# Deformable convolution with two taps instead of one interpolated by matrix products

## The chip, the cores and the metric

The kernel runs on one core of a Trainium2 chip. A core has five engines that run side by side and order themselves by semaphores: TensorE (PE, matrix products; PEld is its weight loads), VectorE (DVE), ScalarE (ACT), GpSimd (POOL) and SyncE (SP, which only starts transfers). The metric is the device time of one execution in microseconds (us). The kernel before takes 2863.0 us (median of 3 runs, 2862.13 to 2863.54).

## The reference

Four convolution-like layers follow each other on a tensor of 16 batches, 64 channels and 32 x 32 pixels. Layers 0, 2 and 3 are the same in both kernels. The change is in layer 1, a deformable 3 x 3 convolution. Per batch:

- a plain 3 x 3 convolution of the normalised input gives 27 maps: for each of the 9 taps an offset in y, an offset in x and a gate;
- for tap k and each pixel, a position is the pixel plus the tap's place plus the offset, and the input is read there by bilinear interpolation of four neighbours, zero outside the image;
- the value is multiplied by a gate (2 x sigmoid) and by the tap's 64 x 64 weight, and the nine taps are summed:

```
y0 = jnp.floor(py); x0 = jnp.floor(px); wy = py - y0; wx = px - x0
corners = [(y0i, x0i, (1 - wy) * (1 - wx)), (y0i, x0i + 1, (1 - wy) * wx),
           (y0i + 1, x0i, wy * (1 - wx)), (y0i + 1, x0i + 1, wy * wx)]
...
return jnp.einsum('bckhw,ock->bohw', val, w.reshape(Co, -1, K))
```

All data is fp32.

## The kernel before

Layer 1 first multiplies the input of a batch by the weights of all nine taps ("z", 12 products, `multiply`), and then interpolates. It does so in two ways. Eight taps are **fetched**: z is written to a table in DRAM, and GpSimd gathers, for each of eight tiles of 128 pixels and each fetched tap, one table row of four neighbours per pixel (`indirect_dma_start`, L448); VectorE weighs the gathered rows and sums them (L668 to L678, "the tree"). One tap is **dense** (`DENSE = 1`, the kernel's ninth tap): its interpolation is a matrix product of z with a matrix of weights, pixels by pixels. That matrix is made in `BLOCKS` = 8 pieces of 128 source pixels by 1024 target pixels, called shares. A weight is the product of two hats, max(0, 1 - |position - row|) and max(0, 1 - |position - column|), and of the gate.

How the hats come about before:

- TensorE spreads the tap's row position and gate over 64 partitions (`spread_rows`, L731) and its column position over all 128 (`spread_columns`, L745): products with a column of the identity, repeated. They land in PSUM, `p_wide`.
- ScalarE makes the row hat and the opened gate on 64 x 512 (`row_hats`, L516 to L519) and the column hat on 128 x 1024 (`column_hats`, L525, L527), each as Abs and then Relu.
- VectorE joins gate and row hat once (L640). TensorE then expands these gated rows for each share with a 0/1 matrix `row_of` (`expand`, L759), into `p_wide` and `p_conv` in turn, and VectorE multiplies the expansion by the column hat (L651), which gives a share. TensorE multiplies the share by z and adds it to `p_y` (`gather_share`, L768).

The batches are pipelined: while batch b is interpolated, the work that leads to batch b+1 is done. It is normalised input (`pads`, L476 to L479, ScalarE), convolution (`convolve`, L699 and L701, TensorE), its copies (`take_conv`, L496 and L498, ScalarE), positions (`place`, VectorE, ahead of tile 3), the 12 z products (L709) with their copies (`take_z`, L506, ScalarE), and the table's transfers (`prep`, SP). GpSimd starts the gathers of b+1 when its positions and its whole table are there and the tile's buffer is free.

Each engine has one written order, in its `main`. On TensorE a batch is: spread rows, turn the last batch's sum, convolve b+1, spread columns, all 12 z products of b+1, then two expansions, and share by share a product and the next expansion. On ScalarE it is: row hats, pads, copies of the convolution, column hats, all 12 copies of z, gate. On VectorE `main` sets the shares between the steps of the tiles; share number 8t/7 must be done by tile t. `close` (L631) adds `p_y` to the result one tile into the next batch.

Of the kernel before, what the change touches and what calls it, by code (L numbers as in the profile page):

```python
# [7 lines left out]
ALU = mybir.AluOpType  # L8
# [5 lines left out]
P = 128  # L14
# [4 lines left out]
DENSE = 1  # L19
# [296 lines left out]
def layer1(nc, xt, d, row_stats, tables, gs, ident, gnmat):  # L316
# [6 lines left out]
    XY, BLOCKS, GS = 2 * FETCHED, 8, 2  # L323
    ROWS = slice(0, 2 * DENSE * LANE)
    SPREADS, TAKES, HATS, PRODUCTS = 1 + DENSE, 2 + DENSE, 1 + DENSE, BLOCKS * DENSE
# [4 lines left out]
    with ExitStack() as ctx:  # L330
# [30 lines left out]
        minus_place = sb("minus_place", [P, 1]); row_of = sb("row_of", [P, BLOCKS, P])  # L361
        rowhat = sb("rowhat", [P, HALF]); opening = sb("opening", [P, HALF]); gated_rows = sb("gated_rows", [P, HALF])
        colhat = [sb(f"colhat{a}", [P, 2, HALF]) for a in range(DENSE)]
        share = [sb(f"share{n}", [P, 2, HALF]) for n in range(GS)]
# [4 lines left out]
        area = [p_wide, p_conv]  # L369
# [11 lines left out]
        spread_out = sem("spread_out"); spread_taken = sem("spread_taken"); hat_ready = sem("hat_ready"); rows_gated = sem("rows_gated")  # L381
        rows_spread = sem("rows_spread"); share_ready = sem("share_ready"); share_used = sem("share_used"); place_known = sem("place_known")
# [16 lines left out]
        def _(sp):  # L399
# [4 lines left out]
            for name, tile in (("wconv", wconv), ("wz", wz), ("base", base), ("obias", obias),  # L404
                               ("place_of", place_of), ("minus_place", minus_place), ("row_of", row_of)):
                sp.dma_start(tile[:], d[name][:]).then_inc(consts_in, 16)
# [49 lines left out]
        def _(act):  # L456
# [43 lines left out]
            def take_z(b, u):  # L500
                if not known(b):
                    act.wait_ge(table_out[u], b * (8 * PIECES) if u == 0 else (b - 1) * (8 * PIECES))
                for i in range(JS * CHUNKS):
# [8 lines left out]
            def row_hats(b):  # L512
                act.wait_ge(spread_out, b * SPREADS + 1)
                if not (known(b) and b == 0):
                    act.wait_ge(rows_gated, b)
                nc.scalar.activation(rowhat[ROWS], p_wide[ROWS, 0], ACT.Abs, bias=minus_place[ROWS]).then_inc(spread_taken, 1)  # L516
                nc.scalar.activation(opening[ROWS], p_wide[ROWS, 1], ACT.Sigmoid).then_inc(spread_taken, 1)
                act.wait_ge(spread_taken, b * TAKES + 1)
                nc.scalar.activation(rowhat[ROWS], rowhat[ROWS], ACT.Relu, bias=1.0, scale=-1.0).then_inc(hat_ready, 1)  # L519

            def column_hats(b, a):
                act.wait_ge(spread_out, b * SPREADS + (a + 2))
                if not (known(b) and b == 0):
                    act.wait_ge(share_ready, b * PRODUCTS + (BLOCKS * (a + 1) - PRODUCTS))
                nc.scalar.activation(colhat[a][:], area[a % 2][:], ACT.Abs, bias=minus_place[:]).then_inc(spread_taken, 1)  # L525
                act.wait_ge(spread_taken, b * TAKES + (a + 3))
                nc.scalar.activation(colhat[a][:], colhat[a][:], ACT.Relu, bias=1.0, scale=-1.0).then_inc(hat_ready, 1)  # L527

            def main(b, u, left):
                row_hats(b)  # L530
# [3 lines left out]
                column_hats(b, 0)  # L534
                if left:
                    take_z(b + 1, 1 - u)
                for a in range(1, DENSE):
                    column_hats(b, a)
                if left:
                    open_gates(b + 1)  # L540

# [4 lines left out]
            take_z(0, 0)  # L546
            join_groups_scalar(nc, act, B - FIRST, gn_rest, gs, 4)
            open_gates(0)
            act.wait_ge(norm_done, 2)
# [3 lines left out]
        def _(dve):  # L553
# [81 lines left out]
            def gate_rows(b):  # L635
# [982 lines left out]
```

## Time and profile before

| what | value |
|---|---|
| median of three runs | 2863.0 us |
| the profiled execution's own time | 2865.66 us |
| its span in the trace | 2863.9 us |
| mean granted TensorE clock over the span | 0.777 of full |
| first gather of layer 1 | 455.8 us |
| last gather of layer 1 | 1768.1 us |

Layer 1 is the stretch from about 390 us to 1780 us, and its steady part repeats 14 times with one period per batch. Times in the trace are counted from the span's start. PEclk or "granted clock" is the TensorE clock as a share of 2.4 GHz; it has two levels, 0.50 and 1.00. An idle time "<-X" was ended by X.

### The profile page before, as it was taken

The page shows a single profiled execution, that of the slowest core. Times are in us where ns is not written, and L with a number is a line of the kernel's source. Part 1 is how long each engine was busy: PE and PEld are TensorE (multiplying, and loading weights), DVE is VectorE, ACT ScalarE, POOL GpSimd, SP SyncE. Part 2 cuts the span into 40 slices and gives each one's busy share as a digit, 9 for nine tenths or more (in the row PEclk, how much of TensorE's full clock was granted, in tenths as well). Part 3 has the DMA queues.
Part 4 walks back from the last instruction along what each step waited for, and adds up shares of the span by engine and source line. Part 5 has one row for each costly group of instructions (what it writes and reads, how often), then busy time and mean ns, then how long its engine had stood idle before and what let it go on. Part 6 is the DMA issues. An engine that isn't in the chain of part 4 may idle for free. (4 is left out here: it accounts for less than half of the span.)

```text
span 2863.9 us, 35638 instructions
## 1 busy us (share of the span) xinstructions
PE 1983.7 (69%) x13396; PEld 1026.7 (36%) x13396; DVE 1995.1 (70%) x1895; ACT 921.9 (32%) x1206; POOL 1502.7 (52%) x1222
## 2 busy tenths in 40 slices
PE   3656655566666666566666664637899888988998
PEld 2445532112222222122222221533555555555555
DVE  4222233676666677766666777788999999999995
ACT  2111133112222221212222110545455445544550
POOL 2000004777777777777777775153454455445542
PEclk9787776566666666656665565788999999999999
DMA  9999956355555445555544553241232222222221
GB/s 369 405 430 429 429 218 175 97 162 162 161 160 149 138 140 159 160 162 161 160 141 135 151 163 116 89 112 25 79 80 59 59 87 70 59 73 76 67 56 59
DMA packets 304105, 442.83 MB, mean 155 GB/s; under 512 B 167004, under 2 KB 249948, under 8 KB 288048
## 3 DMA queue, kind: packets, MB, share of 16 engines
q1 hardware_dynamic: 249648, 289.52, 29.5%
q0 software_dynamic: 54400, 152.53, 19.3%
q8 instruction: 37, 0.61, 0.1%
q14 instruction: 20, 0.16, 0.0%
HBM read 364.96 MB, written 76.89 MB: 154 GB/s over the span
## 5 line engine op out<-in xcount | busy, mean ns | idle before, releaser
L448 POOL DMA_INDIRECT gath<-table,idx x1024 | 1001.6, 978 | 374.1 <-issue 309.2
L768 PE MATMUL p_y<-share,zt 128*64 128x512 f32 x512 | 240.3, 1036 | 354.2 <-DVE share L651 353.3
L668 DVE TENSOR_TENSOR gath<-gath,p_stat 128x2048 f32<-128x2048 f32 x128 | 291.2, 2275 | 89.0 <-DMA gath<-table,idx 89.0
L651 DVE TENSOR_TENSOR share<-p_wide,colhat 128x1024 f32<-128x1024 f32 x64 | 77.6, 1213 | 290.1 <-PE p_wide L759 290.1
L1400 PE MATMUL p_state<-xt,tri_early 128*128 128x512 f32 x512 | 235.3, 603 | 28.7 <-DVE prod L1283 28.7
L1166 POOL TENSOR_TENSOR gated<-gated,outw_early 128x512 f32<-128x512 f32 x64 | 136.9, 2140 | 209.5 <-ACT gated L1228 209.5
L291 PE MATMUL acc<-ring,win_a 128*32 128x128 f32 x3072 | 133.9, 341 | 148.8 <-DMA ring<-in_w 126.5
L768 PEld LDWEIGHTS p_y<-share,zt 128*64 128x64 f32 x512 | 36.4, 197 | 534.9 <-DVE share L651 528.1
L1283 DVE TENSOR_TENSOR prod<-p_state,query 128x2048 f32<-128x2048 f32 x80 | 182.1, 2276 | 59.5 <-PE p_state L1410 59.5
L709 PE MATMUL p_z<-wz,pairs 128*128 128x384 f32 x384 | 173.3, 602 | 42.9 <-ACT zt L506 42.9
L516 ACT ACTIVATE rowhat<-p_wide,minus_place 64x512 f32<-64x512 f32 x16 | 10.9, 682 | 564.7 <-PE p_wide L731 564.7
L1425 PE MATMUL p_sum<-ident,prod 128*128 128x128 f32 x1280 | 158.8, 278 | 22.9 <-DVE prod L1283 22.9
L1425 PEld LDWEIGHTS p_sum<-ident,prod 128*128 128x128 f32 x1280 | 139.9, 142 | 86.4 <-issue 63.9
L291 PEld LDWEIGHTS acc<-ring,win_a 128*32 128x32 f32 x3072 | 107.4, 137 | 169.9 <-DMA ring<-in_w 142.1
L240 DVE COPY win_a<-xh 64x1632 f32 (+1 forms) x32 | 32.1, 1004 | 195.1 <-PE acc L296 194.5
L1308 DVE TENSOR_TENSOR prod<-hidw,y 128x2048 f32<-128x2048 f32 x64 | 159.5, 2534 | 3.1 <-DMA hidw<-in_hidw 2.6
L1150 POOL TENSOR_TENSOR query<-query,expo 128x2048 f32<-128x2048 f32 x15 | 68.3, 4551 | 174.6 <-DVE expo L1256 174.6
L1444 PE MATMUL p_sum<-ident,prod 128*128 128x128 f32 x1024 | 127.2, 278 | 44.9 <-DVE prod L1308 44.9
L673 DVE TENSOR_TENSOR gath<-gath 128x1024 f32<-128x1024 f32 x128 | 155.9, 1218 | 0.5
L433 POOL MEMSET parts<- 128x768 f32 x1 | 0.7, 737 | 294.8 <-POOLq L106 294.8
L1267 DVE TENSOR_TENSOR xt<-key,value 128x2048 f32<-128x2048 f32 x64 | 148.0, 2353 | 2.8 <-DMA value<-in_inb_value 1.1
L699 PE MATMUL p_conv<-sides,wconv 128*128 128x512 f32 x64 | 66.3, 1140 | 112.5 <-ACT pairs L479 112.5
(261 smaller groups left out, 3918.7 us busy)
## 6 DMA issues: line engine op xcount, KB each, us to landing
ring<-in_w SPq DMA_DIRECT2D x64, 2304.0 KB, 19.4
hidw<-in_hidw SPq DMA_DIRECT2D x34, 1024.0 KB, 5.1
table<-zt SPq DMA_DIRECT2D x256, 128.0 KB
table<-zt SPq DMA_DIRECT2D x512, 64.0 KB
gath<-table,idx POOLq DMA_INDIRECT x1024, 3.6
value<-in_inb_value POOLq DMA_DIRECT2D x16, 1024.0 KB, 7.9
xt<-in_x SPq DMA_DIRECT2D x4, 1024.0 KB, 8.0
resid<-xt SPq DMA_DIRECT2D x32, 128.0 KB, 2.4
```

Of the source, the lines that this page charges most:

```text
L291: nc.tensor.matmul(acc[u][g * QUAD:(g + 1) * QUAD, h, q], pair.rearrange("p j b -> p (j b)"), wt[:, g, 4 * h + m], start=(q == 0 and m == ...
L448: nc.gpsimd.indirect_dma_start(out=gath[:, t % SLOTS, k].rearrange("p n c -> p (n c)"), out_offset=None, in_=tables[u], in_offset=bass.Ind ...
L668: tt(g, g, w, ALU.mult).then_inc(weighted, 1)
L673: tt(g[:, :, 0], g[:, :, 0], g[:, :, 1], ALU.add).then_inc(halved, 1)
L709: nc.tensor.matmul(p_z[i % ZS][:], pairs[u][:, 4 * J:4 * J + 4].rearrange("p j w -> p (j w)"), wz[:, m * WIDE:(m + 1) * WIDE], start=True, ...
L768: last = nc.tensor.matmul(p_y[h * C:(h + 1) * C], zt[u][:, j // 2, FETCHED + a, j % 2], share[n % GS][:, h], start=(n == 0), stop=False)
L1166: tt(gated[:, a], gated[:, a], outw[:, a], ALU.mult).then_inc(gated_ready, 1)
L1267: tt(kv[:, j], key[:], value[:, j:j + 1].to_broadcast([P, A, HALF]), ALU.mult).then_inc(kv_ready, 1)
L1283: tt(prod[(u + n) % 2][:], p_state[:], query[u][:], ALU.mult).then_inc(queried, 1)
L1308: tt(prod[(u + TERMS + a) % 2][:], hidw[HOME[a]][:], y[:], ALU.mult).then_inc(hid_scaled, 1)
L1400: nc.tensor.matmul(p_state[:, i], tri[:], term(j, i), start=True, stop=False)
L1425: last = nc.tensor.matmul(p_sum[r][:, k * P:(k + 1) * P], prod[r][:, i, k * P:(k + 1) * P], ident[:], start=(i == 0), stop=(i == A - 1), i ...
```

## The change

`DENSE` becomes 2: seven taps are fetched, two are dense, so there are 56 gathers and 16 shares in a batch. The expansion on TensorE, with `row_of` and `gated_rows`, is gone. TensorE now spreads each of a dense tap's three maps (row position, gate, column position) over all 128 partitions (`spread`, three for each tap, six in a batch), always into `p_wide`. ScalarE copies the row position to SBUF (`rowpos`), opens the gate, and makes the column hat (`take_spread`); then it makes the row hat of every share itself, an Abs with the bias `minus_row[:, j]` and a Relu, straight into the share's buffer (`row_hats`). VectorE folds the gate into the column hat once for each tap (`gate_columns`) and multiplies each share in place. There are four share buffers (`SS`) in place of two.

The orders are rewritten too. The 12 z products of the next batch, their copies and the spreads go in pieces of three between the shares, tile by tile; the spreads of the first dense tap of b+1 are done in batch b.

```
-DENSE = 1
+DENSE = 2
...
+    PRODUCTS = BLOCKS * DENSE
+    UPTO = [PRODUCTS * t // (NT - 1) for t in range(NT)]
+    ROW, GATE, COLUMN = range(3)
...
+            def take_spread(b, a, i):
+                s, c = b * 6 + 3 * a + i, 2 * b + a
+                act.wait_ge(spread_out, s + 1)
+                if i == ROW:
+                    nc.scalar.activation(rowpos[a][:], p_wide[:], ACT.Copy).then_inc(spread_taken, 1)
+                elif i == GATE:
+                    if not (known(b) and c == 0):
+                        act.wait_ge(columns_gated, c)
+                    nc.scalar.activation(opening[:], p_wide[:], ACT.Sigmoid).then_inc(spread_taken, 1)
+                else:
...
+                    nc.scalar.activation(colhat[a][:], p_wide[:], ACT.Abs, bias=minus_place[:]).then_inc(spread_taken, 1)
+                    act.wait_ge(spread_taken, s + 1)
+                    nc.scalar.activation(colhat[a][:], colhat[a][:], ACT.Relu, bias=1.0, scale=-1.0).then_inc(column_ready, 1)
+
+            def row_hats(b, some):
+                for n in some:
+                    a, j = n // BLOCKS, n % BLOCKS
+                    if not (known(b) and b == 0 and n < SS):
+                        act.wait_ge(share_used, b * PRODUCTS + (n + 1 - SS))
...
+                    nc.scalar.activation(part, rowpos[a][:], ACT.Abs, bias=minus_row[:, j:j + 1]).then_inc(row_near, 1)
+                    act.wait_ge(row_near, b * PRODUCTS + (n + 1))
+                    nc.scalar.activation(part, part, ACT.Relu, bias=1.0, scale=-1.0).then_inc(row_ready, 1)
...
             def main(b, u, left):
-                row_hats(b)
+                row_hats(b, (0, 1))
                 if left:
                     pads(b + 1, 1 - u)
                     take_conv(b + 1)
...
+                row_hats(b, (2,))
+                if left:
+                    take_z(b + 1, 1 - u, range(0, 3))
+                take_spread(b, 1, ROW)
+                row_hats(b, (3, 4))
+                if left:
+                    take_z(b + 1, 1 - u, range(3, 6))
+                take_spread(b, 1, GATE)
+                row_hats(b, (5, 6))
+                if left:
+                    take_z(b + 1, 1 - u, range(6, 9))
+                take_spread(b, 1, COLUMN)
+                row_hats(b, (7, 8))
+                if left:
+                    take_z(b + 1, 1 - u, range(9, 12))
+                    take_spread(b + 1, 0, ROW)
+                row_hats(b, (9, 10, 11))
+                if left:
+                    take_spread(b + 1, 0, GATE)
+                row_hats(b, (12, 13))
+                if left:
+                    take_spread(b + 1, 0, COLUMN)
                     open_gates(b + 1)
+                row_hats(b, (14, 15))
...
+            def gate_columns(b, a):
+                dve.wait_ge(column_ready, 2 * b + (a + 1))
+                nc.vector.scalar_tensor_tensor(out=colhat[a][:], in0=opening[:], scalar=2.0, in1=colhat[a][:],
+                                               op0=ALU.mult, op1=ALU.mult).then_inc(columns_gated, 1)
...
-                    tt(share[n % GS][:], area[n % 2][:], colhat[a][:], ALU.mult).then_inc(share_ready, 1)
+                    tt(share[n % SS][:], share[n % SS][:], colhat[a][:], ALU.mult).then_inc(share_ready, 1)
...
-                    upto = PRODUCTS * t // (NT - 1)
+                    upto = UPTO[t]
...
+            def spread(b, u, a, i):
+                s, k = b * 6 + 3 * a + i, FETCHED + a
+                if not (known(b) and s == 0):
+                    pe.wait_ge(spread_taken, s)
...
             def main(b, u, left):
-                spread_rows(b, u)
                 if not (known(b) and b == 0):
                     turn_result(b - 1, 1 - u)
                 if left:
                     convolve(b + 1, 1 - u)
...
+                gather_shares(b, u, 1)
+                if left:
+                    multiply(b + 1, 1 - u, range(0, 3))
+                spread(b, u, 1, ROW)
+                gather_shares(b, u, 2)
+                if left:
+                    multiply(b + 1, 1 - u, range(3, 6))
+                spread(b, u, 1, GATE)
+                gather_shares(b, u, 3)
...
+                gather_shares(b, u, 7)
```

`gather_shares(b, u, t)` multiplies the shares from `UPTO[t-1]` up to `UPTO[t]`; `UPTO` is 0, 2, 4, 6, 9, 11, 13, 16.

On TensorE, in the middle of a batch in the loop, the kernel before has the z products in one run (ten more of them stand where the first "..." is), and then the expansions and the shares' products; `[waits x]` names the semaphore that a row waits for:

```order
L745 MATMUL p_wide<-fold_1,ident 128x4x32 x7
L708 REGISTER_ALU
L709 MATMUL p_z_1<-wz,pairs_1 128x384 [waits z_taken_1] x2
...
L754 REGISTER_ALU [waits rows_gated_1]
L759 MATMUL p_wide<-gated_rows,row_of 128x512 [waits spread_taken_1]
...
L759 MATMUL p_conv<-gated_rows,row_of 128x512 [waits spread_taken_1]
...
L766 REGISTER_ALU [waits y_added_1]
L768 MATMUL p_y<-share_1,zt_1 64x512 [waits share_ready_1]
```

In the changed kernel the same engine has, between the spread of the second tap's row position and that of its gate (L754 both times; a second share's product and two more z products are left out):

```order
L754 MATMUL p_wide<-fold_1,ident 128x4x32 x7
L763 REGISTER_ALU
L765 MATMUL p_y<-share_1,zt_1 64x512 [waits share_ready_1]
L765 MATMUL p_y<-share_1,zt_1 64x512
...
L733 REGISTER_ALU
L734 MATMUL p_z_1<-wz,pairs_1 128x384 [waits z_taken_1]
...
L754 MATMUL p_wide<-fold_1,ident 128x4x32 [waits spread_taken_1]
```

The z products and the next spread now stand behind products that wait for a share.

On ScalarE, at the same place in the changed kernel (L508 is the copy of z, L522 the opened gate, L538 and L540 the two halves of a row hat):

```order
L508 ACTIVATE zt_1<-p_z_1 128x384 [waits z_done_1]
L516 REGISTER_ALU
L521 REGISTER_ALU [waits spread_out_1]
L522 ACTIVATE opening<-p_wide 128x1024 [waits columns_gated_1]
L538 ACTIVATE share_1<-rowpos_1,minus_row 128x1024 [waits share_used_1]
L539 REGISTER_ALU
L540 ACTIVATE share_1<-share_1 128x1024 [waits row_near_1]
```

In the kernel before, ScalarE has no work between a column hat and the next batch's row hat but the z copies and one gate:

```order
L525 ACTIVATE colhat_1<-p_wide,minus_place 128x1024 [waits share_ready_1]
L526 REGISTER_ALU
L527 ACTIVATE colhat_1<-colhat_1 128x1024 [waits spread_taken_1]
L505 REGISTER_ALU [waits table_out1_1]
L506 ACTIVATE zt_1<-p_z_1 128x384 [waits z_done_1]
```

Row hats, which come after a wait for a spread, have been put into ScalarE's order between the copies of z.

## Rows read from the trace of the kernel before

**Rows 1.** Source view of the gather line L448.
```profile
L448 POOL DMA_INDIRECT gath<-table,idx x1024: 942/946/2006, 455.8 to 1768.1; - x171
issue: 309.2, 1015
DMA table<-zt: 64.3, 7
```

**Rows 2.** The page's part 5, VectorE's share line: busy, mean ns, idle before.
```profile
L651 DVE TENSOR_TENSOR share<-p_wide,colhat 128x1024 f32<-128x1024 f32 x64 | 77.6, 1213 | 290.1 <-PE p_wide L759 290.1
```

**Rows 3.** Windows view: span, length, PE, PEld, DVE, ACT, POOL busy, PEclk, DMA, GB/s.
```profile
435.70:437.64 1.94, 1.94 (x33) 1.67 (x32) 0.59 (x3) 1.60 (x3) 0.00 (x0) 1.00 0.26 56
1094.00:1176.00 82.00, 53.75 (x148) 18.87 (x148) 56.03 (x64) 20.02 (x38) 62.40 (x65) 0.62 0.56 156
1134.80:1146.90 12.10, 12.10 (x25) 5.88 (x26) 3.71 (x4) 3.79 (x10) 9.05 (x11) 0.50 0.34 105
1150.60:1153.70 3.10, 3.09 (x5) 1.80 (x6) 0.00 (x0) 0.95 (x3) 2.49 (x3) 0.50 0.36 106
1153.80:1161.40 7.60, 7.60 (x24) 2.77 (x22) 0.64 (x1) 4.18 (x9) 5.77 (x7) 1.00 0.93 234
1167.50:1172.20 4.70, 3.93 (x8) 0.80 (x8) 4.56 (x7) 0.00 (x0) 3.48 (x5) 0.50 0.97 247
```

**Rows 4.** Timeline of VectorE, one batch: start, us, engine, line, idle before.
```profile
1092.63 2.28 DVE L668 TENSOR_TENSOR gath<-gath,p_stat 128x2048 f32<-128x2048 f32 x1
1094.83 1.22 DVE L651 TENSOR_TENSOR share<-p_wide,colhat 128x1024 f32<-128x1024 f32 x1
...
1160.76 1.23 DVE L651 TENSOR_TENSOR share<-p_wide,colhat 128x1024 f32<-128x1024 f32 x1 [21.46 <-PE p_wide L759]
```

**Rows 5.** Timeline of ScalarE, the same batch.
```profile
1128.80 0.79 ACT L476 ACTIVATE sides<-xt,gn_shift,gn_scale 64x496 f32 x1
...
1133.33 1.21 ACT L479 ACTIVATE pairs<-xt,gn_shift,gn_scale 64x256 f32 x2
1142.88 1.53 ACT L498 ACTIVATE parts<-p_conv 32x224 f32<-32x224 f32 x4 [8.34 <-PE p_conv L701]
...
1147.97 1.11 ACT L525 ACTIVATE colhat<-p_wide,minus_place 128x1024 f32<-128x1024 f32 x1
1149.12 1.06 ACT L527 ACTIVATE colhat<-colhat 128x1024 f32<-128x1024 f32 x1
1150.08 0.85 ACT L506 ACTIVATE zt<-p_z 128x384 f32<-128x384 f32 x2
1152.29 0.49 ACT L506 ACTIVATE zt<-p_z 128x384 f32<-128x384 f32 x1 [1.36 <-PE p_z L709]
1153.57 0.49 ACT L506 ACTIVATE zt<-p_z 128x384 f32<-128x384 f32 x1 [0.79 <-PE p_z L709]
1154.40 0.49 ACT L506 ACTIVATE zt<-p_z 128x384 f32<-128x384 f32 x1 [0.34 <-PE p_z L709]
...
1159.54 0.49 ACT L506 ACTIVATE zt<-p_z 128x384 f32<-128x384 f32 x1 [0.17 <-PE p_z L709]
```

**Rows 6.** Timeline of TensorE (each product of 512 columns shows as two instructions).
```profile
435.70 1.94 PE L731 MATMUL p_wide<-fold,ident 128*32 128x128 f32 x32
...
1096.10 1.97 PE L768 MATMUL p_y<-share,zt 128*64 128x512 f32 x4 [6.61 <-DVE share L651]
1098.00 2.08 PE L759 MATMUL p_wide<-gated_rows,row_of 32*128 32x512 f32 x4
...
1134.77 2.07 PE L699 MATMUL p_conv<-sides,wconv 128*128 128x512 f32 x2 [7.02 <-ACT pairs L479]
...
1142.78 3.78 PE L745 MATMUL p_wide<-fold,ident 128*128 128x128 f32 x16
...
1150.61 8.90 PE L709 MATMUL p_z<-wz,pairs 128*128 128x384 f32 x20 [2.50 <-ACT zt L506]
...
1162.04 1.08 PE L768 MATMUL p_y<-share,zt 128*64 128x512 f32 x4 [0.63 <-DVE share L651]
```

More of the change, by code:

```diff
@@ L360, in layer1 @@
         idx = [sb(f"idx{u}", [P, NT, FETCHED], I32) for u in range(2)]
-        minus_place = sb("minus_place", [P, 1]); row_of = sb("row_of", [P, BLOCKS, P])
-        rowhat = sb("rowhat", [P, HALF]); opening = sb("opening", [P, HALF]); gated_rows = sb("gated_rows", [P, HALF])
+        minus_place = sb("minus_place", [P, 1]); minus_row = sb("minus_row", [P, BLOCKS])
+        opening = sb("opening", [P, 2, HALF])
+        rowpos = [sb(f"rowpos{a}", [P, 2, HALF]) for a in range(DENSE)]
         colhat = [sb(f"colhat{a}", [P, 2, HALF]) for a in range(DENSE)]
-        share = [sb(f"share{n}", [P, 2, HALF]) for n in range(GS)]
+        share = [sb(f"share{n}", [P, 2, HALF]) for n in range(SS)]
         p_conv = pb("p_conv", [P, 2, HALF])
@@ L498, in take_conv, with take_z @@
                             nc.scalar.activation(dst, src, ACT.Copy).then_inc(conv_taken, 1)
-            def take_z(b, u):
-                if not known(b):
+            def take_z(b, u, chunks):
+                if not known(b) and chunks[0] == 0:
                     act.wait_ge(table_out[u], b * (8 * PIECES) if u == 0 else (b - 1) * (8 * PIECES))
-                for i in range(JS * CHUNKS):
+                for i in chunks:
                     J, m = i // CHUNKS, i % CHUNKS
@@ L510, in open_gates @@
                 nc.scalar.activation(gate[:], off[:, :, 18:18 + FETCHED], ACT.Sigmoid).then_inc(gate_ready, 1)
[L512 to L527, printed above, removed]
+            def take_spread(b, a, i):
[8 more added lines that the diff above has]
+                else:
+                    if not (known(b) and b == 0):
+                        act.wait_ge(share_ready, b * PRODUCTS + (BLOCKS * (a + 1) - PRODUCTS))
+                    nc.scalar.activation(colhat[a][:], p_wide[:], ACT.Abs, bias=minus_place[:]).then_inc(spread_taken, 1)
+                    act.wait_ge(spread_taken, s + 1)
+                    nc.scalar.activation(colhat[a][:], colhat[a][:], ACT.Relu, bias=1.0, scale=-1.0).then_inc(column_ready, 1)
@@ L545, in _ @@
             take_conv(0)
-            take_z(0, 0)
+            take_z(0, 0, range(JS * CHUNKS))
             join_groups_scalar(nc, act, B - FIRST, gn_rest, gs, 4)
             open_gates(0)
+            for i in range(3):
+                take_spread(0, 0, i)
             act.wait_ge(norm_done, 2)
@@ L695, in convolve @@
                     pe.wait_ge(conv_taken, b * COPIES)
-                    if not (known(b) and b == 1):
-                        pe.wait_ge(share_ready, b * PRODUCTS - PRODUCTS)
                 for q in range(2):
@@ L792, in _ @@
             join_groups_tensor(nc, pe, gnmat[:], gn_rest["mv"][:, :, 0], B - FIRST, gn_rest, gs, 4)
+            for i in range(3):
+                spread(0, 0, 0, i)
             over_batches(pe, main)
@@ L1562, in layouts @@
     a["minus_place"] = -(p % W).astype(np.float32)[:, None]
[L1563 to L1564 removed]
+    block = np.arange(8)
+    a["minus_row"] = -(8 * (block // 2)[None, :] + 2 * (p // W)[:, None] + (block % 2)[None, :]).astype(np.float32)
     band = np.zeros((P, 4, 3, P), np.float32)
```

114 lines of the change are left out of this document (35 added, 79 removed).

## The prediction

> **What bounds the kernel now.** Only layer 1 changes, so its stages are read first. The source view of the gather line [rows 1] gives its period: from the first gather at 455.8 us to the end of the last (1768.1 + 0.95) are 1313 us for 16 batches, 82.1 us a batch, or 1.28 us for each of 64 gathers. One gather is busy 0.946 us, and the usual gap is 309.2 / 1015 = 0.30 us in which GpSimd waits for nothing. Its only other large wait, 64.3 us for the table in seven gaps, lies almost all ahead of the first gather. The windows view of one period [rows 3] shows every other engine below it: of 82 us TensorE is busy 53.75, VectorE 56.03, ScalarE 20.02, at a mean granted clock of 0.62. VectorE's timeline shows the slack in one piece: ahead of a batch's first share it waits 21.46 us [rows 4], 290.1 us in all [rows 2], for TensorE's expansion, which stands behind convolution and twelve z products. It then catches up with the gathers. So the stream of gathers sets the period before, and the other engines' order is hidden under it.
>
> **The change, first as busy time.** GpSimd issues 56 gathers instead of 64: 56 x 1.28 = 71.8 us a batch. VectorE loses an eighth of its work on tiles and one joining of gate and row, and gains eight shares of 1.22 us and two gatings of about 1.2 us: some 62 us. ScalarE gains 16 row hats and the larger takes of six spreads: 20 + 16 x 2.1 + 4 x 1.1 + 2 x 2.1, less 4 for the hats that go, about 58 us. No sum of busy time reaches 82. That would be a gain of 10 us a batch, if the gathers stayed the bound.
>
> **The order, which I think decides.** In the changed kernel, ScalarE makes a row hat only after it has taken the spread written ahead of it; TensorE makes that spread only after three z products and the products of the shares before; and those shares need the last row hats. The four share buffers don't loosen this, because the waits are in the written order of two engines. So a batch is a ring, and I add it up from spread to spread. The terms, at the slow clock (0.50, 1.2 GHz) and at the full one (1.00, 2.4 GHz):
>
> - Copy or Sigmoid of a spread: 1.1 us, from ScalarE's Abs on 128x1024 out of PSUM [rows 5]. A hat, until VectorE can use it: 1147.97 to 1149.12 + 1.06, 2.2; until ScalarE goes on, 2.1. From SBUF both halves could take 1.06, so 2.1 is the lower bound.
> - A share, until TensorE starts on it: 1094.83 to 1096.10 [rows 4, 6], 1.3; until VectorE goes on, 1.2. Gating a column hat has no row; other VectorE instructions of that size take 1.22 [rows 2], and I take 1.2. Weighing a tile: 2.28 x 7/8 = 2.0.
> - A share's product: 1.9 slow (1096.10 to 1098.00), 1.1 full (1162.04) [rows 6]. A z product: 1.28 slow (1152.29 to 1153.57), 0.73 full (1154.40 to 1159.54 for seven) [rows 5].
> - A spread: 3.8 slow (1142.78) [rows 6]. At the full clock this shape has no row; 32 narrower products of as many columns take 1.94 (435.70, at 1.00 [rows 3]). Bounds are 1.9 and 3.8; I take 1.9.
> - Normalised input: 1128.80 to 1133.33 + 1.21, 5.7 us. Convolution: 1134.77 to 1142.88, 8.1 slow; 4.05 if it ran wholly at the full clock. Its copies: 1142.88 to 1147.97, 5.1 [rows 5, 6].
>
> Which clock? Rows 3 show 12.1 us of convolution and spread at 0.50 throughout. The z products that begin after 2.5 us of idle (1150.61) [rows 6] are at 0.50 until 1153.7 and at 1.00 to 1161.4; after the later pause the shares' products are at 0.50 again (1167.5 to 1172.2). In the ring TensorE idles 4.6 us or more in each leg (1.1 + 2.2 + 1.3) and is then busy for up to 9.5. So I take the convolution, a leg's share product and two of its three z products at the slow clock, the third and the spread at the full one, and in legs without z products half the spread (2.85).
>
> - Legs 1 and 2 (row position to gate, gate to column, second tap): copy 1.1, hat 2.2, share 1.3, then product 1.9, z 2 x 1.28 + 0.73, spread 1.9: 11.7 each.
> - Leg 3 (column to the next batch's row position): column hat 2.1, row hat 2.2, share 1.2, gating 1.2, share 1.3, then the same 7.1: 15.1.
> - Leg 4: copy 1.1, hat 2.2, share 1.2, weighing 2.0, share 1.3, product 1.9, spread 2.85: 12.55.
> - Leg 5: 4.6 + 1.9 + 2.85 = 9.35.
> - Leg 6 (last spread, over the batch's end, to the first of the next): column hat 2.1, gate 0.3, four row hats 8.4, input 5.7 and 0.2 to TensorE, convolution 8.1, its copies 5.1, a row hat 2.1, a copy of z 0.5, a z product 0.73, spread 1.9: 35.1.
>
> The sum is 23.4 + 15.1 + 12.55 + 9.35 + 35.1 = 95.5 us, against 82.1 before. All at the slow clock it is 107.2 (14.15 twice, 17.55, 13.5, 10.3, 37.6), all at the full one 82.3 (9.8 twice, 13.2, 10.8, 7.6, 31.1). GpSimd's 71.8 lie under any of these. What hid the ring's pieces before was the gathers' cover: the convolution and z chain was off the path, and VectorE's 21 us stall was paid out of slack. That cover is gone, and the waits of three engines follow one another instead.
>
> The smaller edits: `row_of` (512 KB) is no longer loaded, but the first convolution also waited for ScalarE's input, so nothing; the table's transfers shrink by an eighth, off the path, since the copies of z now end only at leg 3.
>
> Fifteen periods differ by 13.4, +201 us; the last batch has no next batch to prepare and eight gathers fewer, at most 82.1 - 71.8 = 10 less: +191. The profiled execution took 2865.7, so 3057; the median of the runs lies 2.7 lower: **3054 us**.
>
> The Trainium skill's page "Perfetto Trace Analysis" (Matmul Optimizations) holds that matmuls should be issued back to back in batches because the engine scales its power with use. That speaks against cutting the run of twelve z products into threes; this trace agrees, for it is in that run that the clock rises [rows 3]. If the rule decided everything, the ring would be at the slow sum, 107.2, which is the third rival.
>
> **The rivals.**
>
> *The gathers stay the bound: faster.* If the engines ran ahead of one another through the buffers, the period would be 71.8: 2863 - 16 x 10.3 = 2700. For it: the busy sums above. Against it: the written orders, in which each hat stands behind a spread. The point from which it decides is a ring of under 82.1 us; by my terms TensorE must not lose the full clock anywhere in it. This is also what a rule would give: the skill's page "Perfetto Trace Analysis" (Identifying the Most-Contended Engine) takes the engine of highest occupancy for the bottleneck; in rows 3 that is GpSimd with 62.40, so the trace agrees as far as the kernel before goes.
>
> *The ring at the full clock: no change to speak of.* If TensorE's denser work kept it at 1.00, 82.3 a batch: 2863 + 15 x 0.2 - 10 = 2856. Against it: the idle stretches of every leg.
>
> *The ring at the slow clock: slower still.* 107.2: 15 x 25.1 - 10 = +367, 3230. For it: 0.62 mean before; against it, stretches of z products and spreads with little between them, which gained the full clock in rows 3.
>
> **How the numbers follow.** The mixed ring 0.84, gathers bound 0.06, full clock 0.04, slow clock 0.06. Within the mixed ring the period lies between about 88.5 (one leg in two keeps its clock) and 101 (spreads gain little from the full clock: 3.8 in place of 1.9 adds 5.7 to legs 1 to 3 and 1.9 to the others, 103): 15 x 6.5 - 10 = +87 and 15 x 19.1 - 10 = +277. The range is 2950 to 3140; it leaves out the three rivals but for their edges, and a few hundredths of the mixed ring. About 0.2% (6 us) is what can be told from no change: faster 0.08 (the first rival and half of the second), the same 0.01, slower 0.91.
>
> **What would show it.** Right: a period of some 95 us; GpSimd idle about 20 us a batch, waiting for the table; VectorE's shares waiting for ScalarE's row hats in most tiles in place of one long stall; ScalarE waiting for spreads and TensorE for shares, a few us each, several times a batch; a mean granted clock of about 0.7, with z products at both levels. The legs can be read one by one between the spreads. Wrong: gathers 1.25 us apart through whole batches (first rival), or a clock that stays at one level. A leg much shorter than its sum would mean that a product or a hat doesn't wait where I say it does.

## The result, and the profile after

The changed kernel takes **3055.55 us** (median of four runs, 3052.79 to 3055.97) against 2863.27 for the kernel before beside it (2862.13 to 2867.23): a ratio of 1.067, with an interval of 1.065 to 1.069. The forecast was 3054. The profiled execution took 3055.97, with a span of 3054.1, so it is 190.3 us longer than the one of before (2865.66).

Nearly all of it lies in layer 1: VectorE's last sum of that layer starts at 1967.62 us, and at 1778.39 before, 189.2 us earlier. This is the source view of the gather line of the kernel after, the answer to [rows 1]. Its first row names the instructions, the others what ended GpSimd's idle time ahead of them (us, times):

```profile
L450 POOL DMA_INDIRECT gath<-table,idx x896: 942/947/1964, 455.6 to 1955.2; - x180
...
issue: 275.1, 855
DMA table<-zt: 243.4, 15
```

GpSimd's timeline at the starts of two batches (start, length, and in brackets the idle time before and what ended it):

```profile
1107.21 1.50 POOL L450 DMA_INDIRECT gath<-table,idx  x1 [13.93 <-DMA table<-zt]
...
1202.75 1.53 POOL L450 DMA_INDIRECT gath<-table,idx  x1 [13.88 <-DMA table<-zt]
```

From 1107.21 to 1202.75 a batch takes 95.54 us. GpSimd now waits 13.9 us in each for the table of the next batch, which it hardly did before. The windows view of that batch answers to the second row of [rows 3] (busy us of TensorE, its weight loads, VectorE, ScalarE and GpSimd, then the granted clock); three short stretches stand behind it:

```profile
1107.21:1202.75 95.54, 60.18 (x196) 26.88 (x196) 63.73 (x73) 58.19 (x74) 64.52 (x56) 0.73 0.41 115
1138.78:1146.86 8.08, 8.08 (x10) 2.06 (x12) 7.76 (x9) 0.00 (x0) 6.31 (x6) 0.50 0.30 95
1191.30:1193.90 2.60, 2.60 (x5) 1.30 (x4) 0.00 (x0) 0.98 (x2) 0.00 (x0) 0.50 0.00 0
1194.00:1195.90 1.90, 1.90 (x17) 1.75 (x15) 0.00 (x0) 0.49 (x1) 0.00 (x0) 1.00 0.13 32
```

No engine is busy for even 65 of 95.5 us: nothing is full, and everything waits. Who waits for whom is seen in the groups of the page's part 5 (busy, mean ns, idle before, what ended it), the first of which answers to [rows 2]:

```profile
L679 DVE TENSOR_TENSOR share<-share,colhat 128x1024 f32<-128x1024 f32 x256 | 313.1, 1224 | 458.6 <-ACT share L540 454.8
L765 PE MATMUL p_y<-share,zt 128*64 128x512 f32 x1024 | 397.3, 873 | 440.9 <-DVE share L679 440.9
```

VectorE's one long stall for TensorE is gone. In its place it waits 458.6 us ahead of its shares (28.7 a batch), 454.8 of them for ScalarE's row hats, and TensorE waits 440.9 us for VectorE's shares. ScalarE in turn waits for TensorE's spreads: its timeline, in which the seven takes of a spread bound the six legs of the prediction (L518 takes a row position, L522 a gate, L526 a column position):

```profile
1100.42 1.02 ACT L518 ACTIVATE rowpos<-p_wide 128x1024 f32<-128x1024 f32 x1 [1.29 <-PE p_wide L754]
...
1113.07 1.02 ACT L522 ACTIVATE opening<-p_wide 128x1024 f32<-128x1024 f32 x1 [5.25 <-PE p_wide L754]
...
1122.14 1.11 ACT L526 ACTIVATE colhat<-p_wide,minus_place 128x1024 f32<-128x1024 f32 x1 [3.79 <-PE p_wide L754]
...
1157.53 1.02 ACT L518 ACTIVATE rowpos<-p_wide 128x1024 f32<-128x1024 f32 x1 [1.29 <-PE p_wide L754]
...
1168.80 1.02 ACT L522 ACTIVATE opening<-p_wide 128x1024 f32<-128x1024 f32 x1 [1.38 <-PE p_wide L754]
...
1179.94 1.11 ACT L526 ACTIVATE colhat<-p_wide,minus_place 128x1024 f32<-128x1024 f32 x1 [1.29 <-PE p_wide L754]
...
1196.00 1.02 ACT L518 ACTIVATE rowpos<-p_wide 128x1024 f32<-128x1024 f32 x1 [1.29 <-PE p_wide L754]
```

Read from take to take, the legs are 12.65 (leg 4), 9.07 (leg 5), 35.39 (leg 6), 11.27 (leg 1), 11.14 (leg 2) and 16.06 (leg 3): 95.58 together.

One thing is new and not in the prediction. The mean gather rose from 978 to 1156 ns. GpSimd's timeline and VectorE's at the same time show where:

```profile
1115.25 0.95 POOL L450 DMA_INDIRECT gath<-table,idx  x1 [0.30 <-issue]
1116.50 1.79 POOL L450 DMA_INDIRECT gath<-table,idx  x1 [0.30 <-issue]
```

```profile
1116.25 1.23 DVE L679 TENSOR_TENSOR share<-share,colhat 128x1024 f32<-128x1024 f32 x1 [2.69 <-ACT share L540]
```

The gather that begins 0.25 us into a share product lasts 1.79 us, the one ahead of it 0.95. So the runs had two questions: is it the order that costs 13.4 us a batch, or the longer gathers and the added work; and was the kernel before bound by its gathers at all?

### The profile page after: what moved, and what is told of

It reads as the page before. It is cut to its first block and busy times, and to the rows that moved or that the text cites. A ratio compares the mean times of both kernels' runs of the same rounds, so it can differ in the third digit from the quotient of the medians.

```text
span 3054.1 us, 38323 instructions
## 1 busy us (share of the span) xinstructions
PE 2100.3 (69%) x14164; PEld 1161.8 (38%) x14164; DVE 2105.3 (69%) x2039; ACT 1533.2 (50%) x1766; POOL 1537.7 (50%) x1094
## 5 line engine op out<-in xcount | busy, mean ns | idle before, releaser
L450 POOL DMA_INDIRECT gath<-table,idx x896 | 1035.8, 1156 | 526.4 <-issue 275.1
L765 PE MATMUL p_y<-share,zt 128*64 128x512 f32 x1024 | 397.3, 873 | 440.9 <-DVE share L679 440.9
L679 DVE TENSOR_TENSOR share<-share,colhat 128x1024 f32<-128x1024 f32 x256 | 313.1, 1224 | 458.6 <-ACT share L540 454.8
L538 ACT ACTIVATE share<-rowpos,minus_row 128x1024 f32<-128x1024 f32 x256 | 290.5, 1135 | 1.8 <-PE p_y L765 1.4
L695 DVE TENSOR_TENSOR gath<-gath,p_stat 128x1792 f32<-128x1792 f32 x128 | 257.8, 2014 | 35.6 <-DMA gath<-table,idx 33.8
L540 ACT ACTIVATE share<-share 128x1024 f32<-128x1024 f32 x256 | 270.5, 1057 | 8.2
L1410 PE MATMUL p_state<-xt,tri_early 128*128 128x512 f32 x512 | 235.3, 602 | 28.7 <-DVE prod L1293 28.7
L754 PEld LDWEIGHTS p_wide<-fold,ident 128*128 128x128 f32 x1536 | 228.3, 230 | 69.0 <-issue 58.0
L754 PE MATMUL p_wide<-fold,ident 128*128 128x128 f32 x1536 | 233.1, 316 | 2.2 <-ACT opening L522 1.1
L508 ACT ACTIVATE zt<-p_z 128x384 f32<-128x384 f32 x192 | 92.5, 490 | 222.2 <-PE p_z L734 221.9
L1435 PE MATMUL p_sum<-ident,prod 128*128 128x128 f32 x1280 | 158.9, 278 | 22.8 <-DVE prod L1293 22.8
L734 PEld LDWEIGHTS p_z<-wz,pairs 128*128 128x128 f32 x384 | 93.4, 266 | 201.8 <-issue 114.7
```

The source lines that it names most:

```text
L450: nc.gpsimd.indirect_dma_start(out=gath[:, t % SLOTS, k].rearrange("p n c -> p (n c)"), out_offset=None, in_=tables[u], in_offset=bass.Ind ...
L538: nc.scalar.activation(part, rowpos[a][:], ACT.Abs, bias=minus_row[:, j:j + 1]).then_inc(row_near, 1)
L540: nc.scalar.activation(part, part, ACT.Relu, bias=1.0, scale=-1.0).then_inc(row_ready, 1)
L679: tt(share[n % SS][:], share[n % SS][:], colhat[a][:], ALU.mult).then_inc(share_ready, 1)
L695: tt(g, g, w, ALU.mult).then_inc(weighted, 1)
L734: nc.tensor.matmul(p_z[i % ZS][:], pairs[u][:, 4 * J:4 * J + 4].rearrange("p j w -> p (j w)"), wz[:, m * WIDE:(m + 1) * WIDE], start=True, ...
```

## The experiments

**1. The order of TensorE alone.** Each spread, with the z products ahead of it, is written ahead of the share products that it stood behind; the other places are changed alike:

```diff
...
                 if left:
                     multiply(b + 1, 1 - u, range(3, 6))
                 spread(b, u, 1, GATE)
-                gather_shares(b, u, 3)
+                gather_shares(b, u, 2)
                 if left:
                     multiply(b + 1, 1 - u, range(6, 9))
                 spread(b, u, 1, COLUMN)
-                gather_shares(b, u, 4)
+                gather_shares(b, u, 3)
...
```

> The changed kernel with one edit: on TensorE each spread is written ahead of the share products that it stood behind, so spread, then shares, instead of shares, then spread. All instructions, buffers and ScalarE's and VectorE's orders stay. Theory 1 (the ring of written orders sets 95.5 us a batch): with the products of the shares out of the ring a leg loses the share's 1.3 us and the product's 1.9 us, some 15 to 20 us over six legs, and GpSimd becomes the bound: 56 gathers of 1.156 + 0.30 us are 81.5 us a batch, so 3055 - 15 x 14 = 2845, at most 2865; GpSimd no longer waits for the table. Theory 2 (the load sets the time: longer gathers and ScalarE's and VectorE's added work, in whatever order): 3055, within 10 us. Theory 3 (four share buffers are too few): 3055 or slower, since the products of the shares, which free the buffers, come later.

Measured: 2888.95 us, 1.0085 of the kernel before (1.0071 to 1.0098), 167 us less than the changed kernel. The source view of its gathers, whose last row here names who waited for them, and behind it their group in part 5:

```profile
L450 POOL DMA_INDIRECT gath<-table,idx x896: 942/947/1912, 454.9 to 1789.7; - x180
...
DMA table<-zt: 60.8, 1
...
DVE gath L695: 323.9, 113
```

```profile
L450 POOL DMA_INDIRECT gath<-table,idx x896 | 1063.0, 1186 | 333.6 <-issue 272.7
```

GpSimd waits for a table once, ahead of its first gather, and VectorE waits for gathers 113 times. The written order did set the 95.5. The gathers that come to the front are worth 56 x (1.186 + 0.304) = 83.4 us a batch, 2 more than the estimate. That is some 29 of the 44 us by which the expected 2845 was missed (24 above the range); most of the rest is the first batch, which takes 79.6 us in the changed kernel, and so had no 14 us to give. The same four buffers served, so they were not what held the ring.

**2. The operand of the share product in PSUM, order as in the changed kernel.**

```diff
-                    tt(share[n % SS][:], share[n % SS][:], colhat[a][:], ALU.mult).then_inc(share_ready, 1)
+                    tt(share[n % SS][:].rearrange("p h x -> p (h x)").rearrange("p (f x) -> p f x", f=4), share[n % SS][:].rearrange("p h x -> p (h x)").rearrange("p (f x) -> p f x", f=4),
+                       p_stat[:, 0:256].rearrange("p (o x) -> p o x", o=1).to_broadcast([P, 4, 256]), ALU.mult).then_inc(share_ready, 1)
```

> The changed kernel, with the share product on VectorE reading as its second operand 256 values per partition of a PSUM tile, repeated four times, in place of the gated column hat in SBUF (so the weights of the two interpolated taps are not those of the reference). Same size, same order, same waits. Theory of contention: a gather beside a VectorE instruction with both operands in SBUF lasts longer; beside one with an operand in PSUM it doesn't. Then the mean gather falls from 1156 ns to about 1000, and the gathers over 1.0 us from 361 of 896 to some 150 (those beside the gating and the sums of the trees). Theory 1 (ring): the period stays at 95.5 and the time at 3055, within 10 us, and GpSimd's wait for the table grows from 13.9 to about 22 us a batch. Theory 2 (the longer gathers are part of what sets the time): 56 x 0.15 = 8 us a batch, so 2925 to 2935. If the gathers stay at 1156 ns, it isn't the operand's memory that stretches them.

Measured: 3049.04 us, 1.064 of before (1.063 to 1.066). Part 5:

```profile
L450 POOL DMA_INDIRECT gath<-table,idx x896 | 897.9, 1002 | 652.5 <-DMA table<-zt 359.0
```

The gathers are short again, 1002 ns, and nothing is gained but 6.5 us: of the 138 us that GpSimd saves (1035.8 were its busy time), 126 come back as idle time, most of it for the table (359.0 in place of 243.4). From the second batch's first gather to the last batch's a batch takes 95.55 us in the mean, and 95.47 in the changed kernel. The longer gathers are real and are no part of the 95.5.

**3. The kernel before with seven gathers a tile in place of eight.**

```diff
-                    for k in range(FETCHED):
+                    for k in range(FETCHED if known(b) and b == 0 else FETCHED - 1):
...
```

VectorE's wait for the gathers of a tile is lowered to match.

> The kernel before, without the gather of the eighth fetched tap from the second batch on (VectorE weighs and sums what stood in the buffer). Nothing else changes. If the stream of gathers set the period of the kernel before: 56 x 1.28 = 71.8 us a batch, 15 batches at 10.3 less: 2863 - 154 = 2709; 2700 to 2730. If another chain stood close behind it (VectorE's busy 56 us plus its 21.5 us stall are 77.5): 2863 - 15 x 4.6 = 2794 at best. If the gathers were not the bound: 2863.

Measured: 2853.3 us, 0.996 of before (0.994 to 0.997): 12.8 us, where the prediction's reading of the kernel before would have 154. First GpSimd's timeline at the starts of two batches, then TensorE's between two of VectorE's runs of shares, then VectorE's first share:

```profile
1102.23 0.94 POOL L448 DMA_INDIRECT gath<-table,idx  x1 [11.08 <-DMA table<-zt]
...
1184.38 0.94 POOL L448 DMA_INDIRECT gath<-table,idx  x1 [9.31 <-DVE yt L678]
```

```profile
1124.47 1.98 PE L768 MATMUL p_y<-share,zt 128*64 128x512 f32 x4 [1.36 <-DVE share L651]
1126.38 3.09 PE L731 MATMUL p_wide<-fold,ident 128*32 128x128 f32 x32
...
1137.08 2.07 PE L699 MATMUL p_conv<-sides,wconv 128*128 128x512 f32 x2 [7.02 <-ACT pairs L479]
...
1152.92 8.90 PE L709 MATMUL p_z<-wz,pairs 128*128 128x384 f32 x20 [2.50 <-ACT zt L506]
1161.75 1.13 PE L759 MATMUL p_wide<-gated_rows,row_of 32*128 32x512 f32 x4
```

```profile
1163.08 1.22 DVE L651 TENSOR_TENSOR share<-p_wide,colhat 128x1024 f32<-128x1024 f32 x1 [22.20 <-PE p_wide L759]
```

The period stays: 82.15 us in this batch (1102.23 to 1184.38), 81.2 in the mean of the 14 from the second batch on, against 81.8 before. The eighth of its work that GpSimd lost is now almost all idle time. So the kernel before had a ring too: the last share product (1124.47), the spread of the rows, the input, the convolution, the z products, the first expansion (1161.75, 37.3 us later), and then eight shares among VectorE's tiles for the rest, in which VectorE waits for nothing (1163.08 to 1211). The stall of 22.20 us was not paid out of slack.

**4. That ring made shorter.** The twelve z products move behind the first three share products, four behind each, with seven gathers (first run) and with all eight (second).

```diff
-                if left:
-                    multiply(b + 1, 1 - u, range(JS * CHUNKS))
...
                     if n + 2 < PRODUCTS:
                         expand(b, n + 2)
+                    if left and n < CHUNKS:
+                        multiply(b + 1, 1 - u, range(n * JS, n * JS + JS))
```

> The kernel before without its eighth gather from the second batch on (2853), and besides the twelve z products moved: four of them behind each of the first three share products on TensorE, in place of all twelve ahead of the first expansion. Theory R (the kernel before was held by two things at 82 us at once, the gathers and a ring: last share, spread of the rows, input, convolution, z products, expansion, eight shares among VectorE's tiles): the ring loses the z products' 9.3 us (1150.6 to 1159.9 in the trace of before), so some 9 us a batch: 2853 - 15 x 9 = 2718; 2715 to 2760. Theory V (VectorE's tile work or the table's transfers hold it): 2853, within 10 us.

> The kernel before with all its gathers, and the twelve z products moved behind the first three share products, four behind each, as in the run that had an eighth of the gathers left out. Two limits stood at 82 us by the runs so far; this takes one away and leaves the other. If the stream of 64 gathers at 0.98 + 0.30 us is a limit of its own, the period stays at 82 us and the time within 15 us of the kernel before (2845 to 2870), with GpSimd no longer waiting for a table and VectorE now waiting for gathers. If the gathers had not been a limit at all, the time falls as far as in that run, to about 2760.

Measured: 2758.14 us with seven gathers (0.960 of before, 0.959 to 0.962), and 2899.37 with eight (1.011, 1.008 to 1.014). GpSimd's timeline at two starts of a batch and VectorE's at the first share, of the run with seven, then the gathers' group of the run with eight:

```profile
1139.26 0.94 POOL L448 DMA_INDIRECT gath<-table,idx  x1 [3.44 <-DMA table<-zt]
...
1213.54 0.94 POOL L448 DMA_INDIRECT gath<-table,idx  x1 [3.10 <-DMA table<-zt]
```

```profile
1171.60 1.23 DVE L651 TENSOR_TENSOR share<-p_wide,colhat 128x1024 f32<-128x1024 f32 x1 [10.04 <-PE p_wide L759]
```

```profile
L448 POOL DMA_INDIRECT gath<-table,idx x1024 | 1039.2, 1015 | 373.6 <-issue 309.2
```

With seven, the period falls to 74.3 us (74.6 in the mean of 14), and VectorE's stall from 22.20 to 10.04: theory R, at the slow end of its range. The ring gave 6.6 us a batch where 9 were expected; at 74.6 the gathers (56 of 993 ns and their gaps, about 73 us) are close behind it again, and VectorE waits for them 53 times. With eight, the gathers alone hold the time, as one of the two answers had it, but the size was missed: 64 x (1.015 + 0.302) = 84.3 us a batch, over the 82.1 of before, because the mean gather grew from 978 to 1015 ns. GpSimd's and VectorE's timelines show where: of the gathers that begin under VectorE's first addition of a tile (L673, both operands in SBUF) 96 of 124 last over 1.05 us here, and 44 of 118 in the kernel before; that is nearly all of the growth. So both limits stood at 82 us, and taking away either alone gains next to nothing.

**5. The changed kernel with one instruction for a row hat in place of two.**

```diff
-                    nc.scalar.activation(part, rowpos[a][:], ACT.Abs, bias=minus_row[:, j:j + 1]).then_inc(row_near, 1)
-                    act.wait_ge(row_near, b * PRODUCTS + (n + 1))
-                    nc.scalar.activation(part, part, ACT.Relu, bias=1.0, scale=-1.0).then_inc(row_ready, 1)
+                    nc.scalar.activation(part, rowpos[a][:], ACT.Relu, bias=1.0, scale=-1.0).then_inc(row_ready, 1)
```

> The changed kernel with the Abs left out of each row hat, so that a hat is one ScalarE instruction and not two (the hats are then not those of the reference). The order is that of the changed kernel. Theory 1 (ring): each of legs 1 to 5 holds one row hat, leg 6 holds five, so 10 x 1.135 = 11.4 us leave a ring of 95.6, and 84.2 a batch are left, just above the 83 us of the gathers: 3055 - 15 x 11.4 = 2884; 2880 to 2910. Theory 2 (only the other engines' load counts, ScalarE is busy half the time and is off the path): 3055, within 10 us.

Measured: 2878.32 us (1.004 of before, 1.002 to 1.005), 6 below the number of theory 1 and 2 below its range. ScalarE's takes again, from one row position of the next batch to the next:

```profile
1104.41 1.02 ACT L518 ACTIVATE rowpos<-p_wide 128x1024 f32<-128x1024 f32 x1 [1.29 <-PE p_wide L752]
...
1122.28 1.11 ACT L526 ACTIVATE colhat<-p_wide,minus_place 128x1024 f32<-128x1024 f32 x1 [3.55 <-PE p_wide L752]
...
1151.77 1.02 ACT L518 ACTIVATE rowpos<-p_wide 128x1024 f32<-128x1024 f32 x1 [1.29 <-PE p_wide L752]
...
1186.65 1.02 ACT L518 ACTIVATE rowpos<-p_wide 128x1024 f32<-128x1024 f32 x1 [1.29 <-PE p_wide L752]
```

The period is 82.24 us here (1104.41 to 1186.65; 82.65 in the mean of 14), and leg 6, which holds five hats, falls from 35.39 to 29.49: 5.9 for 5 x 1.135 = 5.7. So ScalarE, busy for only 61% of a batch of the changed kernel, is on the path. Hat by hat the saving is seen only in part: legs 1 and 4 lose 1.2 us each, legs 3 and 5 2.4 and 2.6, and leg 2 nothing, 13.3 in all where 11.4 were expected. What shifts between those four legs was not taken apart.

**6. The reordered kernel (1) with its share products' operand in PSUM, as in (2).**

> The reordered kernel (each spread ahead of the share products) with the share product's second operand read from a PSUM tile, 256 values repeated, in place of the gated column hat (so the weights of the interpolated taps are not those of the reference). Theory A (gathers bound the reordered kernel): the mean gather falls to 1.00 us; then the next limit shows, and that is what is open: if the ring with the convolution in it still takes about 82 us (the order of legs 1 to 5 shortened, leg 6 not), 2825 to 2860 and GpSimd waits for the table some 10 us a batch; if that ring is well under 80 us, 2720 to 2760. Theory B (contention has no part): 2889.

Measured: 2825.33 us (0.984 of before, 0.983 to 0.986), the first of the two answers, at the edge of its range. The gathers' source view has "DMA table<-zt: 147.1, 14" where (1) had 60.8 once. GpSimd's timeline at the starts of two batches:

```profile
1406.86 0.94 POOL L450 DMA_INDIRECT gath<-table,idx  x1 [8.37 <-DMA table<-zt]
...
1488.70 0.94 POOL L450 DMA_INDIRECT gath<-table,idx  x1 [8.32 <-DMA table<-zt]
```

With gathers of 1013 ns GpSimd waits 8.3 us in each, and the ring of the reordered kernel shows: 81.84 us. It does so from the fifth batch on; the first four take 73.5 to 78.7 us, so the mean is lower, (1725.3 - 453.9) / 16 = 79.5.

**7. Input, convolution and copies one batch ahead, on (1).** What is added here falls away at its old place, and the first and last batches are written out to match; the core is:

```diff
                     take_spread(b + 1, 0, ROW)
+                if left == 2:
+                    pads(b + 2, u)
...
                 row_hats(b, (14, 15))
+                if left == 2:
+                    take_conv(b + 2)
...
                 gather_shares(b, u, 6)
+                if left == 2:
+                    convolve(b + 2, u)
                 gather_shares(b, u, 7)
```

> The reordered kernel of the run before it (each spread ahead of the share products), and besides the normalised input, the convolution and its copies are made one batch ahead: the input on ScalarE behind the take of the next batch's row position, the convolution on TensorE ahead of the last share products, its copies on ScalarE behind a batch's last row hats. The long leg 6 (35.4 us) loses input, convolution and copies, some 19 us. Theory A (the reordered kernel is bound by the stream of its gathers, which VectorE's share products stretch: 56 x (1.18 + 0.30) = 83 us a batch): no gain on 2889, 2880 to 2895, and VectorE still waits for gathers. Theory B (it is still bound by a ring of written orders, now of about 83 us, and the full GpSimd is chance): about 10 us a batch less, 2889 - 150 = 2740.

Measured: 2882.11 us (1.004 of before, 1.003 to 1.005): theory A. The ring, 81.8 us by (6), lay under the gathers' 83.4, and a shorter one alone gains 7 us.

**8. Both together, with the gated column hat in PSUM.** On (7), the convolution uses the spreads' tile, with waits to match, and the two banks that it frees hold the hat:

```diff
-        p_conv = pb("p_conv", [P, 2, HALF])
+        p_hat = pb("p_hat", [P, 2, HALF])
...
-                nc.vector.scalar_tensor_tensor(out=colhat[a][:], in0=opening[:], scalar=2.0, in1=colhat[a][:],
+                nc.vector.scalar_tensor_tensor(out=p_hat[:], in0=opening[:], scalar=2.0, in1=colhat[a][:],
...
-                    tt(share[n % SS][:], share[n % SS][:], colhat[a][:], ALU.mult).then_inc(share_ready, 1)
+                    tt(share[n % SS][:], share[n % SS][:], p_hat[:], ALU.mult).then_inc(share_ready, 1)
```

> The kernel of the run before it, with one more edit: the convolution goes to the same PSUM tile as the spreads, and in the two banks that it frees VectorE puts the gated column hat, so that each share product has one operand in SBUF and one in PSUM. It computes all that the reference does. Theory A (the gathers set the time, stretched by share products from SBUF alone): the mean gather falls from 1.18 to 1.00 us, 56 x 1.30 = 72.8 us a batch, 2889 - 16 x 10.5 = 2721; 2700 to 2760, faster than both kernels. Theory B (a ring sets the time): as the run before it, within 20 us, since the convolution in the spreads' tile makes the order tighter, not looser.

Measured: **2743.76 us** (2741.76 to 2745.43), 0.956 of the kernel before (0.955 to 0.957) and 10% below the changed one: it beats both. The gathers' group, then GpSimd's timeline and VectorE's at the same times:

```profile
L452 POOL DMA_INDIRECT gath<-table,idx x896 | 919.0, 1026 | 333.6 <-issue 272.4
```

```profile
1101.60 1.81 POOL L452 DMA_INDIRECT gath<-table,idx  x1 [0.30 <-issue]
...
1116.61 0.95 POOL L452 DMA_INDIRECT gath<-table,idx  x1 [0.30 <-issue]
```

```profile
1101.36 1.23 DVE L676 SCALAR_TENSOR_TENSOR p_hat<-opening,colhat 128x1024 f32<-128x1024 f32 x1
...
1116.37 1.21 DVE L686 TENSOR_TENSOR share<-share,p_hat 128x1024 f32<-128x1024 f32 x1
```

The gather that begins 0.24 us into a share product lasts 0.95 us now. The one that begins 0.24 us into the gating lasts 1.81: that instruction reads both its tiles from SBUF and writes to PSUM, so a result in PSUM doesn't spare the gather. The gathers set the period, 56 x (1.026 + 0.304) = 74.5 us; the estimate of 72.8 had them at 1.00.

## Why the prediction came out, point by point

- **The ring of written orders, 95.5 us a batch: held**, and shown by two edits, the order alone (1) and a term of it alone (5). Leg by leg, foreseen and measured: 11.7 and 11.27, 11.7 and 11.14, 15.1 and 16.06, 12.55 and 12.65, 9.35 and 9.07, 35.1 and 35.39. Leg 6 holds term by term: hats to 1132.91 10.8 (10.8), input 5.9 (5.9), convolution 8.1 (8.1), copies 5.1 (5.1), the rest 5.5 (5.2). In the other legs some of the agreement is of terms that offset each other, as the points on leg 3 and the clock show.
- **From the period to the time: right in part by luck.** GpSimd's timeline at the starts of the second and the last batch:

```profile
535.16 1.78 POOL L450 DMA_INDIRECT gath<-table,idx  x1 [0.31 <-issue]
...
1871.68 1.62 POOL L450 DMA_INDIRECT gath<-table,idx  x1 [13.80 <-issue]
```

  The 14 batches between them take 95.47 us each, and 81.81 before: 191 us more. The first batch, which the sum counted as a fifteenth of this kind, takes 79.6 us and 84.6 before, 5 less. The last, which the sum had 10 us shorter, is 3.4 us longer from its first gather to the layer's last sum (95.9 against 92.6). So the term of -10 is wrong in its place and its reason, and the size of the two that stand there instead happens to be near it.
- **Leg 3, the clock of the z products.** TensorE's timeline, and VectorE's ahead of it:

```profile
1185.63 1.98 PE L765 MATMUL p_y<-share,zt 128*64 128x512 f32 x4 [4.72 <-DVE share L679]
1188.11 1.97 PE L765 MATMUL p_y<-share,zt 128*64 128x512 f32 x4 [0.51 <-DVE share L679]
1190.02 4.17 PE L734 MATMUL p_z<-wz,pairs 128*128 128x384 f32 x6
1194.02 1.95 PE L754 MATMUL p_wide<-fold,ident 128*128 128x128 f32 x16
```

```profile
1184.30 1.27 DVE L679 TENSOR_TENSOR share<-share,colhat 128x1024 f32<-128x1024 f32 x1 [5.43 <-ACT share L540]
1185.50 1.21 DVE L669 SCALAR_TENSOR_TENSOR colhat<-opening,colhat 128x1024 f32<-128x1024 f32 x1
1186.83 1.22 DVE L679 TENSOR_TENSOR share<-share,colhat 128x1024 f32<-128x1024 f32 x1
```

  Two share products stand ahead of leg 3's z products; the first lies under the gating of the next column hat (1185.50), as the sum has it. The second starts 8.17 us after the take at 1179.94, where 8.0 were foreseen. The miss of 1.0 is behind it: the three z products take 4.00 us in place of 3.29, all at 0.50 (1191.30 in the windows view), where the sum had the third at the full clock.
- **The clock: levels as foreseen, places in part not.** The whole convolution was at 0.50 and the spread behind z products at 1.00, 1.95 us (1.9 taken, with no row of that shape). But against 3.29 for the z products of each leg they took 4.00 in leg 3, 3.73 in leg 1 (whose share product was at the full clock, 1.08 us for 1.9) and 3.01 in leg 2 (1174.94 to 1177.95); and in legs 4 and 5 the spreads took 3.10 and 3.48 where 2.85 stood, while their share products took 1.98 and 1.08 where 1.9 stood. The mean of the batch is 0.73 (some 0.7).
- **Busy sums: two right, GpSimd's mis-sized.** VectorE 63.7 (62), ScalarE 58.2 (58). GpSimd's 71.8 took 1.28 us for each gather; with a mean of 1.156 us they take 56 x 1.46 = 81.8. So GpSimd's wait for the table is 13.9 us a batch and not 20. It cost next to nothing in this kernel: 6.5 us by (2).
- **"The stream of gathers sets the period before, and the other engines' order is hidden under it": half wrong.** The gathers fill 82 us, but (3) and (4) show a ring of the same length beside them. The step that failed is the reading of VectorE's stall of 21.46 us [rows 4] as slack. VectorE then runs without a wait from 1160.76 to 1209, until the ring comes round again. The forecast's sum did not use this reading, as it set a ring against a measured period. The Trainium skill's page "Perfetto Trace Analysis" (Identifying the Most-Contended Engine) takes the engine of highest occupancy as the one to improve first; for the kernel before that was GpSimd, and (3) doesn't agree: an eighth less of its work gave 0.4%.
- **The rivals.** "The gathers stay the bound" was priced at 2700. With the order out of the way (1) the gathers did become the bound, at 2889: the mechanism was possible and its price wrong by the longer gathers, with which it is no case of faster. Only with an operand in PSUM is it one (8). Neither the clock all slow nor all full was seen. The upper end of the range was mis-added: with every spread slow, leg 6 too grows by 1.9, so the ring is 105 us and not 103, and the 101 taken for it has no working.
- **Signs.** VectorE's shares wait for row hats (107 times), TensorE's products for shares, ScalarE's takes for spreads: as written. No run took the smaller edits one by one, so what each of them did isn't known.

## What to carry to other kernels

Where no engine is full, add up the waits along the written orders from one event to its repeat: that sum, and not the busy sums, gave the period to 0.1 us in 95.5, though some of its terms offset each other; the tenth of a microsecond is luck, the ring is not. A long wait that ends just in time isn't slack until a run without the supposed bound shows it; two limits of the same length look like one. And a spread that no one's order needs to stand behind a product should be issued ahead of it: six moved spreads, with the z products ahead of them, were worth 167 us here.

## What the hardware showed that was not expected

A gather on GpSimd that begins under a VectorE instruction reading two tiles in SBUF lasts longer, 1.79 us in place of 0.95 under a share product of 1.23; with one operand in PSUM it doesn't (0.95). Of the 236 gathers of the changed kernel that begin under a share product 207 last over 1.05 us; of the 194 in (2) and the 231 in (8), with an operand in PSUM, none does. Over all gathers the mean goes from 1156 to 1002 ns with that operand alone changed (2). Where the gathers bound the period, the operand's place was worth 64 us (1 against 6), and 138 us in the kernel of (8) against that of (7), whose convolution has another tile besides. The Trainium skill's page "SBUF — State Buffer" (SBUF: two separate sides) states that VectorE and GpSimd share a pair of ports, which a VectorE instruction with two SBUF inputs holds to its end against a GpSimd instruction that reads SBUF, if it starts first. The gather reads its indices from `idx` in SBUF, and the rows agree: the gather at 1116.50 ends 0.8 us after the share product that it began under, which is nearly its own length. Which of the gather's accesses is held up, no run here shows.
